# First self-attention: selection on Pool for one side of the mask, the values' bias behind the mean, and links of VectorE and Scalar in other rounds

## What was changed

The mask goes behind the scores in TensorE's order and covers the first branch alone. Pool then sets the masked weights of the second and third branch to 1 with one affine selection per round, and the weighted sums wait for Pool and go to the end of the round. The masked sums and the base keep the first and the fourth branch, and their products carry the column of ones, so that the counts come from them. The values' bias is taken out of the loop: the weights of a row add up to 1, so it is put, summed over the branches, into the transposed mean by Scalar, and taken off the null values beforehand. Scalar copies the values out of PSUM and makes the first guess by Ln and Exp; one Newton step is left. Squares, query bias and sum of squares stand in other rounds than before.

```diff
+            sp.dma_start(n.bvc[:, 0:BR], w["L0_attn_bV_C"]).then_inc(n.self0_loaded, 16)
             sp.dma_start(n.bo[:], row(w["L0_attn_bO"]).to_broadcast([128, C])).then_inc(n.self0_loaded, 16)
...
             dve.tensor_copy(n.CB[:], half[:]).then_inc(made, 1)
             dve.wait_ge(sink_done, 1)
-            dve.tensor_tensor(n.SINKV[:].rearrange("p (h d) -> p h d", d=D), v_nulls[:].rearrange("p (h d) -> p h d", d=D),
-                              esink[:].unsqueeze(2).to_broadcast([128, 64, D]), ALU.mult).then_inc(made, 1)
-            for k in range(3):
-                den = n.NUMB[:, k].rearrange("p (h k) -> p h k", k=D + 1)[:, :, D:D + 1]
-                dve.tensor_tensor(den, esink[:].unsqueeze(2), count[:].unsqueeze(2), ALU.add).then_inc(made, 1)
-            dve.tensor_tensor(n.SINKD[:], esink[:], count[:], ALU.add).then_inc(made, 1)
-            dve.wait_ge(made, 8)
+            dve.tensor_tensor(v_nulls[:], v_nulls[:], bv[:], ALU.subtract).then_inc(made, 1)
+            dve.wait_ge(made, 4)
+            sink = n.SINK[:].rearrange("p (h k) -> p h k", k=D + 1)
+            dve.tensor_tensor(sink[:, :, 0:D], v_nulls[:].rearrange("p (h d) -> p h d", d=D), esink[:].unsqueeze(2).to_broadcast([128, 64, D]), ALU.mult).then_inc(made, 1)
+            dve.tensor_copy(sink[:, :, D:D + 1], esink[:].unsqueeze(2)).then_inc(made, 1)
+            dve.wait_ge(made, 6)
...
+            def keep(b, r):
+                p4 = P[:, r % 2].rearrange("p (g j q) -> p g j q", g=G, j=3)
+                pool.wait_ge(p_done, 4 * b + r + 1)
+                pool.affine_select(p4[:, :, 1:3], p4[:, :, 1:3], pattern=[[0, G], [16, 2], [1, T]], compare_op=ALU.is_ge, fill=1.0, base=-16, channel_multiplier=-1).then_inc(p_kept, 1)
...
             for b, r in ROUNDS:
+                if there(b):
+                    keep(b, r)
                 if r == 0 and b == -1:
                     add_bias(0, 2)
                 if r == 0 and b == 0:
...
+            def a_v(b):
+                act.wait_ge(v_ps, b + 1)
+                if b > 2:
+                    act.wait_ge(pv_done, 4 * (b - 2))
+                out = values(b % 3).rearrange("p h (r k) -> p h r k", r=BR)[:, :, :, 0:D]
+                act.activation(out, bank[5].rearrange("p (r h d) -> p h r d", r=BR, d=D), ACT.Copy).then_inc(v_rows, 1)
+            def a_guess(b):
+                act.wait_ge(mean, b + 1)
+                act.activation(LN[:], SS[:], ACT.Ln).then_inc(log, 1)
+                act.wait_ge(log, b + 1)
+                act.activation(Y[:], LN[:], ACT.Exp, scale=-0.5).then_inc(guess, 1)
...
-                act.activation(CT[:], bank[7][:, 0:T], ACT.Copy).then_inc(cT, 1)
+                if b == 0:
+                    act.wait_ge(bv_sum, 1)
+                act.activation(CT[:], bank[7][:, 0:T], ACT.Identity, bias=n.bvc[:, BR:BR + 1]).then_inc(cT, 1)
+            act.preload_act_table_set("natural_log_exp_and_others")
             for b, r in ROUNDS:
                 if there(b):
...
                     a_xt(b + 2)
+                if r == 1 and there(b + 2):
+                    a_sq(b + 2)
                 if r == 2 and there(b + 1):
                     a_qt(b + 1)
                 if r == 2 and there(b + 2):
-                    a_sq(b + 2)
+                    a_guess(b + 2)
                 if r == 3 and there(b - 1):
                     b_ctx(b - 1)
+                if r == 3 and there(b + 2):
+                    a_v(b + 2)
...
                 pe.wait_ge(v_rows, b + 1)
-                for br in range(BR):
-                    at = 41 * br
-                    last = pe.matmul(bank[5][:, br * 128:(br + 1) * 128], n.CF[:, CNM + br * 128:CNM + (br + 1) * 128],
-                                     values(b % 3)[:, :, at:at + D], start=True, stop=True)
+                for i, br in enumerate((0, 3)):
+                    last = pe.matmul(bank[5][:, i * 144:(i + 1) * 144], n.CF[:, CNM + br * 128:CNM + (br + 1) * 128],
+                                     values(b % 3)[:, :, 41 * br:41 * br + D + 1], start=True, stop=True)
                 last.then_inc(ms_ps, 1)
...
                     pe.wait_ge(p_done, 4 * b + r)
                 for g in range(G):
-                    pe.matmul(bank[g][:, 0:NQ], n.CB[:, BI:BI + 128], n.CB[:, BMASK:BMASK + NQ], start=True, stop=False)
+                    rows = slice(32 * g, 32 * g + 32)
+                    pe.matmul(bank[g][:, 0:NQ], KZ[rows, b % 2, r], QT[rows, b % 2], start=True, stop=False)
                 for g in range(G):
-                    rows = slice(32 * g, 32 * g + 32)
-                    last = pe.matmul(bank[g][:, 0:NQ], KZ[rows, b % 2, r], QT[rows, b % 2], start=False, stop=True)
+                    last = pe.matmul(bank[g][:, 0:T], n.CB[:, BI:BI + 128], n.CB[:, BMASK:BMASK + T], start=False, stop=True)
                 last.then_inc(s_ps, 1)
             def weighted(b, r):
-                pe.wait_ge(p_done, 4 * b + r + 1)
+                pe.wait_ge(p_kept, 4 * b + r + 1)
                 if r == 0 and b > 0:
                     pe.wait_ge(oT, b)
                 for br in range(3):
...
                     score(b, r)
-                done = 4 * b + r - 1
-                if there(done // 4):
-                    weighted(done // 4, done % 4)
                 if r == 0 and there(b - 2):
                     b_project(b - 2)
                 if r == 0 and there(b + 2):
...
                     a_v(b + 2)
                 if r == 3 and there(b - 1):
                     b_transpose(b - 1)
+                done = 4 * b + r - 1
+                if there(done // 4):
+                    weighted(done // 4, done % 4)
         @n.block.vector
...
                 dve.wait_ge(n.x_loaded[part], 16)
+                if part == 1:
+                    dve.wait_ge(loaded, 16 * 8)
+                    dve.tensor_reduce(n.bvc[:, BR:BR + 1], n.bvc[:, 0:BR], AX.X, ALU.add).then_inc(bv_sum, 1)
                 for b in range(lo, hi):
                     dve.bn_stats(stats[:, b, 0:6], n.X[:, b * C:(b + 1) * C]).then_inc(s["stats"], 1)
...
-            def a_v(b):
-                dve.wait_ge(v_ps, b + 1)
-                if b > 2:
-                    dve.wait_ge(pv_done, 4 * (b - 2))
-                out = values(b % 3).rearrange("p h (r k) -> p h r k", r=BR)[:, :, :, 0:D]
-                cols4 = lambda a: a.rearrange("p (r h d) -> p h r d", r=BR, d=D)
-                dve.tensor_tensor(out, cols4(bank[5]), cols4(bv[:]), ALU.add).then_inc(v_rows, 1)
             def a_ss(b):
                 dve.wait_ge(sq, b + 1)
                 dve.tensor_reduce(SS[:], SQ[:].rearrange("p (h d) -> p h d", d=D), AX.X, ALU.add).then_inc(ss, 1)
-            def a_guess(b):
+            def a_mean(b):
                 dve.wait_ge(ss, b + 1)
                 dve.tensor_scalar(SS[:, 0:48], SS[:, 0:48], 1.0 / D, RMS_EPS, ALU.mult, ALU.add).then_inc(mean, 1)
-                dve.wait_ge(mean, b + 1)
-                dve.tensor_scalar(SI[:], SS[:].bitcast(I32), 1, None, ALU.arith_shift_right).then_inc(guess, 1)
-                dve.wait_ge(guess, 2 * b + 1)
-                dve.tensor_scalar(Y[:].bitcast(I32), SI[:], -1.0, 1597463007.0, ALU.mult, ALU.add).then_inc(guess, 1)
-                dve.wait_ge(guess, 2 * (b + 1))
-                for k in range(3):
-                    step = 9 * b + 3 * k
-                    if k > 0:
-                        dve.wait_ge(newton, step)
-                    dve.tensor_tensor(A1[:], Y[:], Y[:], ALU.mult).then_inc(newton, 1)
-                    dve.wait_ge(newton, step + 1)
-                    dve.scalar_tensor_tensor(A2[:], A1[:], -0.5, SS[:], ALU.mult, ALU.mult).then_inc(newton, 1)
-                    dve.wait_ge(newton, step + 2)
-                    dve.scalar_tensor_tensor(Y[:], A2[:], 1.5, Y[:], ALU.add, ALU.mult).then_inc(newton, 1)
+            def a_newton(b):
+                dve.wait_ge(guess, b + 1)
+                dve.tensor_tensor(A1[:], Y[:], Y[:], ALU.mult).then_inc(newton, 1)
+                dve.wait_ge(newton, 3 * b + 1)
+                dve.scalar_tensor_tensor(A2[:], A1[:], -0.5, SS[:], ALU.mult, ALU.mult).then_inc(newton, 1)
+                dve.wait_ge(newton, 3 * b + 2)
+                dve.scalar_tensor_tensor(Y[:], A2[:], 1.5, Y[:], ALU.add, ALU.mult).then_inc(newton, 1)
             def a_rope(b):
-                dve.wait_ge(newton, 9 * (b + 1))
+                dve.wait_ge(newton, 3 * (b + 1))
                 q3 = QK[:].rearrange("p (h d) -> p h d", d=D)
                 dve.tensor_tensor(q3, q3, Y[:].unsqueeze(2).to_broadcast([128, 64, D]), ALU.mult).then_inc(scaled, 1)
...
             def b_base(b):
                 dve.wait_ge(ms_ps, b + 1)
-                out = NUMB[:, b % 3].rearrange("p (h r k) -> p h r k", r=BR, k=D + 1)[:, :, :, 0:D]
-                dve.tensor_tensor(out, bank[5].rearrange("p (r h d) -> p h r d", r=BR, d=D),
-                                  SINKV[:].rearrange("p (h r d) -> p h r d", r=BR, d=D), ALU.add).then_inc(base, 1)
```

(66 more changed lines are left out.)

## What the kernel has to compute

```
q = rope(rms_norm(heads(X @ WQ + bQ)))        # 4 branches x 16 heads
v = heads(X @ WV + bV)
k = tile(rope(heads(X @ WK + bK)), 4)
w = einsum('bhqd,bhkd->bhqk', q, k) / norm(k)
w = w * full_mask     # (dist >= g) & (dist < h), (h, g) = (16,0), (128,16), (128,0), (64,144)
# a masked score is 0, so its key still has weight exp(0) = 1
probs = softmax(concat([w, tanh(sink_scalars)]))
out = probs[..., :T] @ v + probs[..., T:] * v_nulls
y = (out per branch @ WO + bO).mean over the 4 branches
```

## Where the time went without the edit

| what | us |
|---|---|
| median of 3 runs (lowest, highest) | 644.51 (637.16, 646.85) |
| the profiled execution: time, span | 642.55, 640.8 |
| busy over the span: TensorE, VectorE, Scalar, Pool | 550.4, 321.6, 224.1, 117.2 |
| exp of the stage (L322), 32 of them, from 35.2 to 142.5 | 1.452 each |
| scores (L394) and mask passes (L391), busy in the stage | 29.7, 26.1 |
| VectorE, one each: values' bias (L479), base (L519), numerator sum (L527) | 0.692, 0.688, 0.603 |
| VectorE: two links of the guess (L489, L491), one link of a Newton step (L497, L499, L501) | 0.196, 0.195, 0.225 |
| VectorE: query and key bias (L471), scaling (L506), rope (L221, L222, L227, L228) | 0.680, 0.681, 0.692, 0.684, 0.427, 0.420 |
| VectorE: reciprocal (L529), division (L532), sum over branches (L536), sum of squares (L483) | 0.553, 0.692, 1.071, 0.676 |
| Scalar: a bank of 128 x 512 copied (L326) | 0.592 |

### One profiled run, no edit

The page is one execution under the profiler, slowest core; times in us unless marked ns, Lnnn a source line. Parts: engine busy times, 40 slices in busy tenths (PEclk is TensorE's granted clock), DMA queues, the critical chain, the costliest instruction groups (busy, mean ns, idle before and its releaser), DMA issues. The chain is left out here.

```text
span 640.8 us, 11470 instructions
## 1 busy us (share of the span) xinstructions
PE 550.4 (86%) x4496; PEld 327.8 (51%) x4508; DVE 321.6 (50%) x757; ACT 224.1 (35%) x336; POOL 117.2 (18%) x105
## 2 busy tenths in 40 slices
PE   0999999986999999947777989968799787999995
PEld 0445555543763777843433456644576443444442
DVE  2668888824244666233124645412567254554453
ACT  1145554550266544406210124432245412212221
POOL 5200000001011333124173323323423110000000
PEclk9999999998699999968989999988789968999999
DMA  7900000000000950000202200003000050011111
GB/s 234 263 3 2 2 2 2 1 2 0 8 3 0 270 126 2 1 3 23 49 20 71 66 3 3 3 2 80 8 2 3 1 113 0 21 33 33 37 25 33
DMA packets 41549, 24.84 MB, mean 39 GB/s; under 512 B 15507, under 2 KB 38445, under 8 KB 41400
## 3 DMA queue, kind: packets, MB, share of 16 engines
q1 hardware_dynamic: 40156, 22.43, 13.8%
q0 software_dynamic: 768, 0.87, 0.5%
q10 hardware_dynamic: 576, 0.85, 0.4%
HBM read 19.48 MB, written 3.29 MB: 36 GB/s over the span
## 5 line engine op out<-in xcount | busy, mean ns | idle before, releaser
L322 ACT ACTIVATE a_P<-a_ps 128x1536 f32<-128x1536 f32 x32 | 46.5, 1452 | 51.0 <-PE a_ps L394 51.0
L1930 ACT ACTIVATE e_SG<-e_ps 128x512 f32<-128x512 f32 x34 | 20.3, 597 | 72.9 <-PE e_ps L1945 72.9
L1991 DVE TENSOR_TENSOR e_HU<-e_ps,e_SG 128x512 f32<-128x512 f32 x32 | 22.1, 692 | 42.0 <-PE e_ps L1956 42.0
L236 PE MATMUL a_ps<-CB 128*128 128x512 bf16 x93 | 24.3, 400 | 18.4 <-DVE a_XN L467 14.7
L1956 PE MATMUL e_ps<-e_HW,W 128*128 128x512 f32 x64 | 32.6, 593 | 0.7 <-DVE e_HW L1994 0.7
L1945 PE MATMUL e_ps<-XTA,W 128*128 128x512 f32 x64 | 32.7, 592 | 0.0
L1944 PE MATMUL e_ps<-XTA,W 128*128 128x512 f32 x64 | 32.6, 592 | 0.0
L1261 ACT ACTIVATE a_PT<-a_ps 128x1024 f32<-128x1024 f32 x16 | 16.4, 1024 | 39.8 <-PE a_ps L1353 39.8
L394 PE MATMUL a_ps<-a_QT,a_KZ 32*128 32x384 f32 x256 | 29.7, 533 | 0.0
L391 PE MATMUL a_ps<-CB 128*128 128x384 bf16 x128 | 26.1, 327 | 3.9 <-ACT a_P L322 3.9
L669 ACT ACTIVATE x_PT<-x_ps 77x512 f32<-77x512 f32 x32 | 18.1, 592 | 30.8 <-PE x_ps L746 30.8
(11 more groups left out here) (327 smaller groups left out, 1135.3 us busy)
## 6 DMA issues: line engine op xcount, KB each, us to landing
W<-in_L_ffn_W SPq DMA_DIRECT2D x48, 64.0 KB, 1.9
WGU<-in_L_ffn_w_gate SPq DMA_DIRECT2D x8, 256.0 KB, 5.3
WGU<-in_L_ffn_w_up SPq DMA_DIRECT2D x8, 256.0 KB, 5.4
WD<-in_L_ffn_w_down SPq DMA_DIRECT2D x8, 256.0 KB, 5.5
SELF<-in_const_sel SPq DMA_DIRECT2D x1, 768.0 KB, 5.3
slots_scratch<-w_ZERO SPq DMA_DIRECT2D x1, 645.0 KB, 5.0
l_ROWS<-slots_scratch SPq DMA_DIRECT2D x2, 258.0 KB, 3.1
ld_half<-in_const_half ACTq DMA_DIRECT2D x1, 512.0 KB, 3.9
```

What stands on the lines that cost most here:

```text
L236: pe.matmul(bank, n.CB[:, BI:BI + 128], n.CB[:, 0:BANK], start=True, stop=True)
L322: act.activation(P[:, r % 2].rearrange("p (g n) -> p g n", g=G), scores, ACT.Exp).then_inc(p_done, 1)
L1930: act.activation(SG[:, q], bank[q], ACT.Silu).then_inc(silu, 1)
L1991: dve.tensor_tensor(HU[:, q], bank[2 + q], SG[:, q], ALU.mult).then_inc(hu, 1)
```

## Timing with the edit

New time over old: 1.0176, so slower.

The kernel takes 652.83 us (median, 651.44 to 653.88) where it took 644.62 us before; the ratio is 1.0176, with a 95% interval of 1.0112 to 1.024. The forecast was 635 us, on the other side. The ratios leave out single executions that ran longer at a lower granted clock, so they are not the quotients of the medians given. The profiled execution took 653.72 us with a span of 652.0 us, against 642.55 and 640.8 us before; the two medians lie 8.2 us apart, the two spans 11.2 us.

The account below looks back on a forecast made before the run. TensorE was taken to set the stage's pace, with VectorE's tighter order taking back part of the gain: 1.06 us a batch, 8.5 us over eight, less 1 to 2 us possible at the start; forecast 635 us, range 623 to 646.

Parts of the forecast that it names:

- off the path: Pool's selection in each round: priced at 1.09 us, with a whole round before it is needed, so costing the stage nothing.
- tighter: VectorE's order in a batch: base, Newton, rope, bias and numerator in succession, then the sum of squares; Scalar waits in round 2.
- the mean of the squares: VectorE's result that Scalar waits for inside round 2, forecast at about 9.35 us from the exp of round 0.
- The strongest way to the other side: With waits for Scalar in rounds 1 and 2, TensorE's granted clock falls in this stage and it ends at 655 us.
- The sum of the rounds: One batch of four rounds, summed from table durations: next batch starts at about 13.15 us, saving 1.06 us, 8.5 over eight.
- VectorE's relief: VectorE sheds about 3.5 us a batch: bias, guess, two Newton steps and a shorter reduction.
- Scalar's order: Scalar waits for the mean inside round 2, ahead of the next exp; the fourth exp starts at 9.95 instead of 9.3 us.
- The start: Before the rounds: the second normalization waits for all weights, which may cost 1 to 2 us, partly regained by smoother overlap.

## Looking back

### Why the prediction was wrong

**The main cause.** Pool's selection reads SBUF while VectorE works on the query links, and in these traces a VectorE instruction that reads two SBUF tensors and starts while the selection runs is held until the selection is done. In the batch read in the trace the last Newton link took 1.00 us instead of 0.225 and the first rope output 1.20 instead of 0.427: 1.55 us on a chain that Scalar's next exp and TensorE's next products wait for. With the selection left out a batch took 13.22 us instead of 14.72 (at full clock) and the kernel 637.49 us instead of 652.83; with a memset of the same elements in its place, which writes as much but reads nothing, the kernel took 635.15 us and both links were as short as before the change. The Trainium skill, "SBUF — State Buffer", section "Who interferes with whom", states that an instruction of VectorE with two SBUF inputs contends with one of GpSimd (here called Pool) that reads SBUF, "not with one that only writes it". The traces agree: 0.23 us beside the memset, 1.00 us beside the selection, 2.30 us instead of 0.69 beside Pool's addition of a bias.

**The step that failed.** The prediction said that the selection, priced at 1.09 us, "has a whole round before it is needed, so it is off the path". Price and slack were right: the selection took 1.10 us in the median, and the weighted sums waited for it for 0.2 us in all. What was missed is that an engine off the path can still lengthen what is on it, here by 1.55 us a batch on an engine whose order the same prediction calls tighter: the mean of the squares, which Scalar waits for, was forecast for 9.35 us behind the batch's first exp, came at 9.32 us without the selection and at 10.83 us with it. In the sum the effect of the selection on VectorE stood at nothing; over the 32 rounds it measured 10.9 us.

**The second loss, the clock.** The strongest way to the other side was put as TensorE's clock falling because of Scalar's waits, with 655 us. It did fall, in some batches, and a round of 3.42 us then took 4.87 to 4.99 us. Spare passes of TensorE in those waits kept the granted clock at 1.00 and took the 32 rounds from 115.44 to 109.55 us, so the fall cost 5.9 us. But Scalar's waits alone did not bring it about: without the selection Scalar still waited 1.36 us for the mean, TensorE waited 0.30 and 1.04 us in turn, and the clock stayed at 1.00. With the selection TensorE waited 1.15 and 1.16 us, and behind these it fell in three batches of five; what parts the three from the other two stays open. The prediction had the event and a wrong condition for it, and that its 655 us lies near the measured 652.83 us is luck, as the clock made only 5.9 us of the loss.

**The sum of the rounds.** 13.15 us a batch was forecast from the durations of VectorE, Scalar and TensorE; without the selection it is 13.22 us. 8.5 us were to be gained from the 107.28 us that the 32 rounds took before, which gives 98.8; with the memset the rounds took 98.63 us. So the pace of the three engines was counted well, and the loss of 16.8 us against it (115.44 - 98.63) is 10.9 us of held links with what waits for them, and 5.9 us of clock. The forecast of 635 us is lower than its own terms: 644.5 less 8.5, and some of 1 to 2 us for the start on top, come to 636 to 638 us. That the kernel with the memset took 635.15 us does not bear it out: its stage ended 6.8 us earlier than before (146.78 against 153.57 us), which is what the terms give.

**VectorE's relief.** About 3.5 us a batch were to go, some 0.4 of it by a shorter reduction over the branches. Without the selection VectorE's busy time in a batch fell from 11.50 to 9.00 us, by 2.5. The reduction did fall from 1.071 to 0.686 us, but the division ahead of it now writes in another order and rose from 0.692 to 1.07 us or more, also without any work on Pool (1.112 in the mean). That item is worth nothing, and the batch came out as forecast all the same.

**Scalar's order.** Squares and guess do hold the exps in rounds 1 and 2, as forecast. Putting them back into later rounds with the selection kept gave 653.17 us (645.33 to 656.98), no gain that stands clear of the spread, and 14.41 us a batch at full clock: TensorE then waited 2.06 us for the keys, which come from the same chain of VectorE, and the division was held as well.

**The start.** 1 to 2 us were forecast for the second normalization; the first exp came 2.35 us later. In three other runs, whose code is the same up to that point, it came 1.32 to 1.99 us later. Most of it is elsewhere. In the first phase Scalar's Tanh waits for all its loads, one of which is now the values' bias for 128 partitions, 256 KB, instead of a small table. It starts at 10.99 us instead of 9.27 (first line before, second after):

```profile
9.27 0.26 ACT L165 ACTIVATE ld_esink<-ld_sinks 128x64 f32<-128x64 f32 x1 [5.26 <-DMA ld_count<-in_const_count]
10.99 0.26 ACT L165 ACTIVATE ld_esink<-ld_sinks 128x64 f32<-128x64 f32 x1 [6.98 <-DMA ld_bv<-in_L_attn_bV_H]
```

and the first normalization follows at 14.10 instead of 12.06. This was read from the two traces and not tried by itself.

### What to carry to other kernels

Before work is handed to Pool, look at which VectorE instructions will run beside it and how many SBUF tensors each reads: here those with two stood still until Pool's instruction ended if that read SBUF, and those that took one operand from PSUM or read one tensor did not. Being early enough for its consumer does not make it free; if VectorE's chain is the tight one, its links have to fall between Pool's instructions, or Pool's work has to be one that only writes. And price a new wait of TensorE twice: its length, and the slower rounds that may follow when the granted clock falls.

### What the runs showed of the hardware that was not expected

- Pool and VectorE take turns, in either direction. In the trace after the change, the selection that started at 73.26 us, while a product of VectorE from two SBUF tensors was still running until 73.61, took 1.32 us instead of 1.10, and the rope output that started in it at 73.65 took 1.20 us, to 74.85. A reduction over 512 elements of one tensor, beside a selection (78.10 against 77.93 to 79.03), kept its 0.69 us. So did the product for the keys, which takes one operand from PSUM, although it ran wholly inside a selection:

```profile
48.06 1.10 POOL L303 TENSOR_SCALAR_AFFINE_SELECT a_P<-a_P 128x1024 f32<-128x1024 f32 x1 [4.08 <-ACT a_P L345]
...
48.33 0.69 DVE L531 TENSOR_TENSOR a_KZ<-a_ps,CF 128x512 f32<-128x512 f32 x1 [0.81 <-ACT a_QT L327]
```

With Scalar's and VectorE's links put back into their old rounds that product ran from 76.49 to 77.17 us, and the selection that started beside it at 76.80 kept its 1.10 us.
- In the kernel after the change the granted clock fell in a batch whose single waits of TensorE were no longer than 1.16 us, and was back at full in the next round: 0.98, 0.67 and 1.00 in three successive rounds. In two other batches with the same waits it stayed at 1.00.
- Writing a 128 x 512 result with neighbours four elements apart took VectorE's division 1.07 us where writing in order took 0.69 us; reading its input eight elements apart had cost the reduction the same 0.4 us before.
